# Second mixture of experts: slot lists by one-hot matmuls, block rows by indirect loads, weighted results added into the output

## The diff under test

The slot table in DRAM and its filling go. The slot numbers are split into block and row in the block; one-hot tensors of both, on VectorE, are multiplied on TensorE into a table that names, for each of 56x128 slots, its node and its weight. GpSimd fetches a block's rows by that table from a DRAM copy of the normalised nodes, three blocks ahead. `K.X` is stored to the output early in the stage. A block's results are multiplied by the slot weights on VectorE, and GpSimd adds them with an indirect DMA that adds in memory, each such DMA after the one before has landed; empty slots go to 128 spare rows behind the output. The front part's loops are unrolled, and the router bias is added by a matmul.

```diff
@@ relations @@
-
-            sp.wait_ge(empty_ready, RING_T)
-            for s in range(RING_T):
-                sp.dma_start(K.slots.rearrange("(a s p) d -> p a s d", s=RING_T, p=BLOCK)[:, :, s, :],
-                             empty[:, s:s + 1, :].broadcast_to([BLOCK, SLOT_BLOCKS // RING_T, ROW])).then_inc(K.slots_empty, 16)
             sp.dma_start(K.index1, K.srcf.bitcast(I32)).then_inc(index_stored, 16)
...
                 normalised(u, u)
-            own = K.own_v
-            own.eng = v
-            own.link(nc.vector.memset(empty, 0.0))
-            own.link(nc.vector.tensor_copy(K.nrm[:, 4:5], K.parti[:]))
-            for s in range(RING_T):
-                nc.vector.tensor_scalar(empty[:, s, D:ROW].bitcast(I32), K.nrm[:, 4:5], float(2 * N + s * BLOCK), None, ALU.add).then_inc(empty_ready, 1)
             groups(v, group)
...
@@ experts1 @@
         def _(sp):
             for dst, src in loads:
                 sp.dma_start(dst, src).then_inc(loaded, 16)
-            for dst, src in big:
+            for lo, hi in PARTS:
+                sp.dma_start(K.out3[lo:hi], K.X[lo:hi]).then_inc(x_kept, 16)
+            for dst, src in big[0:2]:
                 sp.dma_start(dst, src).then_inc(loaded_big, 16)
-            sp.wait_ge(scattered, scattered_base + 16 * 2 * NT)
-            for u in range(TURN):
-                sp.dma_start(rows[u], block_of(K.slots, u)).then_inc(rows_in[u], 16)
-            with sp.Fori(1, TURNS) as i:
-                for u in range(TURN):
-                    sp.wait_ge(stored[u], i * 16)
-                    sp.dma_start(rows[u], block_of(K.slots, i * TURN + u)).then_inc(rows_in[u], 16)
-            for u in range(TURN):
-                sp.wait_ge(stored[u], 16 * TURNS)
             for g in range(NG):
-                for k in range(2):
-                    for lo, hi in PARTS:
-                        sp.dma_start(ys_node[lo:hi, k, g * GRP:(g + 1) * GRP, :],
-                                     K.node_ys[k * N:(k + 1) * N, :].rearrange("(p t) d -> p t d", t=NT)[lo:hi, g * GRP:(g + 1) * GRP, :]
-                                     ).then_inc(ys_in[g], 16)
-            for g in range(NG):
-                sp.wait_ge(out_ready, GRP * (g + 1))
+                sp.wait_ge(xs_ready, g + 1)
                 for lo, hi in PARTS:
-                    sp.dma_start(K.out3[lo:hi, g * GRP:(g + 1) * GRP, :], K.X[lo:hi, g * GRP:(g + 1) * GRP, :]).then_inc(out_stored, 16)
-            sp.wait_ge(out_stored, 16 * NG * len(PARTS))
+                    sp.dma_start(K.xn3[lo:hi, g * GRP:(g + 1) * GRP, :], bufs[g % 2][lo:hi]).then_inc(xn_out[g % 2], 16)
+            for dst, src in big[2:4]:
+                sp.dma_start(dst, src).then_inc(loaded_big, 16)
+            sp.wait_ge(added, 16 * SLOT_BLOCKS)
 
         @block.gpsimd
         def _(pool):
 
             nc.gpsimd.iota(K.ranki[:P], pattern=[[0, NT], [-1, E8]], base=E8, channel_multiplier=0).then_inc(consts, 1)
             nc.gpsimd.iota(rowi, pattern=[[1, 128]], base=0, channel_multiplier=0).then_inc(consts, 1)
-            pool.wait_ge(rows_kept, NG)
-            pool.wait_ge(K.slots_empty, 16 * RING_T)
-
-            for k in range(2):
-                pool.wait_ge(slots_ready, k + 1)
-                pool.wait_ge(ids_ready, k + 1)
-                for t in range(NT):
-                    nc.gpsimd.indirect_dma_start(K.slots, bass.IndirectOffsetOnAxis(ap=slot_i[:, k, t:t + 1], axis=0),
-                                                 rows_node[:, t, :], None).then_inc(scattered, 16)
-            with pool.Fori(0, TURNS) as i:
-                for u in range(TURN):
-                    hold(pool, K, y_out, i * TURN + u + 1)
-                    nc.gpsimd.indirect_dma_start(K.node_ys, bass.IndirectOffsetOnAxis(ap=rows[u][:, D:ROW].bitcast(I32), axis=0),
-                                                 K.ys[:, u % RING_T, :], None).then_inc(stored[u], 16)
+            for b in range(2):
+                pool.wait_ge(xn_out[b], 16 * len(PARTS) * len(range(b, NG, 2)))
+            pool.wait_ge(x_kept, 16 * len(PARTS))
+            pool.wait_ge(table_ready, 1)
+
+            def gather(j):
+                nc.gpsimd.indirect_dma_start(K.rows[:, j % RING_T, :], None, K.xn, bass.IndirectOffsetOnAxis(ap=from_i[:, j:j + 1], axis=0)
+                                             ).then_inc(rows_in[j % RING_T], 16)
+            for j in range(RING_T - 1):
+                gather(j)
+            for j in range(SLOT_BLOCKS):
+                if j + RING_T - 1 < SLOT_BLOCKS:
+                    if j > 0:
+                        pool.wait_ge(rowT_psum, j)
+                    gather(j + RING_T - 1)
+                pool.wait_ge(y_out, j + 1)
+                if j > 0:
+                    pool.wait_ge(added, j * 16)
+                nc.gpsimd.indirect_dma_start(K.out, bass.IndirectOffsetOnAxis(ap=to_i[:, j:j + 1], axis=0),
+                                             K.ys[:, j % RING_T, :], None, compute_op=ALU.add).then_inc(added, 16)
 
@@ experts1, scalar @@
+            for t in range(NT):
+                act.wait_ge(xt_psum, t + 1)
+                if t >= GRP:
+                    act.wait_ge(lg_psum, t - GRP + 1)
+                nc.scalar.copy(K.xTs[:, t % GRP].rearrange("p k n -> p (k n)"), PS[:, t % 4, 0:DK * P]).then_inc(xt_free, 1)
...
@@ experts1, tensor @@
+            def logits(t):
+                pe.wait_ge(xt_free, t + 1)
+                lg = PS[:P, 4, t * E8:(t + 1) * E8]
+                for k in range(DK):
+                    nc.tensor.matmul(lg, K.xTs[:, t % GRP, k, :], wr[:, k, :], start=k == 0, stop=False)
+                nc.tensor.matmul(lg, K.ones[0:1, 0:P], br, start=False, stop=True).then_inc(lg_psum, 1)
+            for t in range(NT):
+                if t % GRP == 0:
+                    pe.wait_ge(xs_ready, t // GRP + 1)
+                if t >= 4:
+                    pe.wait_ge(xt_free, t - 3)
+                for k in range(DK):
+                    last_k = nc.tensor.transpose(PS[:, t % 4, k * P:(k + 1) * P], bufs[t // GRP % 2][:P, t % GRP, k * 128:(k + 1) * 128], K.ident[:P, :P])
+                last_k.then_inc(xt_psum, 1)
+                if t >= 2:
+                    logits(t - 2)
+            logits(NT - 2)
+            logits(NT - 1)
 
             pe.wait_ge(picks_ready, 1)
             nc.tensor.matmul(PS[:P, 7, 0:NT * E8], before[:P, 0:P], picked.rearrange("p t e -> p (t e)"), start=True, stop=True)
             nc.tensor.matmul(PS[:P, 7, NT * E8:2 * NT * E8], K.ones[:P, 0:P], picked.rearrange("p t e -> p (t e)"),
                              start=True, stop=True).then_inc(prefix_psum, 1)
-            pe.wait_ge(slots_ready, 3)
+            for c in range(2 * NT):
+                if c % NT == 0:
+                    pe.wait_ge(onehots_ready, c // NT + 1)
+                last_c = nc.tensor.matmul(PS[:, 6, 0:2 * SLOT_BLOCKS], in_row[:, c, :], ids_weights[:, c].rearrange("p a j -> p (a j)"),
+                                          start=c == 0, stop=c == 2 * NT - 1)
+            last_c.then_inc(table_psum, 1)
+            pe.wait_ge(experts_ready, 1)
 
             def transposed(i, u):
 
-                s = u % TURN
-                pe.wait_ge(rows_in[s], 16 * (i + 1 + u // TURN))
-                if i is not None and not (isinstance(i, int) and i * TURN + u < 2):
+                s = u % RING_T
+                pe.wait_ge(rows_in[s], (i * (TURN // RING_T) + u // RING_T + 1) * 16)
+                if not (isinstance(i, int) and i * TURN + u < 2):
                     pe.wait_ge(rowT_ready, i * TURN + u - 1)
                 for k in range(DK):
-                    last_k = nc.tensor.transpose(PS[:, u % 2, k * 128:(k + 1) * 128], rows[s][:, k * 128:(k + 1) * 128], K.ident[:])
-                last_k.then_inc(xt_psum, 1)
+                    last_k = nc.tensor.transpose(PS[:, u % 2, k * 128:(k + 1) * 128], K.rows[:, s, k * 128:(k + 1) * 128], K.ident[:])
+                last_k.then_inc(rowT_psum, 1)
...
@@ experts1, vector @@
-                    nc.vector.tensor_tensor(tile_of(lgs, g * GRP + u), PS[:P, 4 + u % 3, 0:E8], brB, ALU.add).then_inc(lg_free, 1)
...
-            def front(g, buf, first):
-
-                if not first:
-                    v.wait_ge(xt_psum, g * GRP)
-                    hold(v, K, rows_kept, g - 1)
...
+            for g in range(NG):
+                buf = bufs[g % 2]
+                if g >= 2:
+                    v.wait_ge(xt_psum, (g - 1) * GRP)
+                    v.wait_ge(xn_out[g % 2], 16 * len(PARTS) * (g // 2))
+                for u in range(GRP):
+                    t = g * GRP + u
+                    own.step(nc.vector.tensor_scalar(buf[:P, u], K.X[:P, t, :], K.rstd[:P, t:t + 1], K.nmr[:P, t:t + 1], ALU.mult, ALU.add))
                 own.settle()
                 own.link(nc.vector.tensor_tensor(buf[:P], buf[:P], spread_group(gamma_beta[:, 0:D]), ALU.mult))
```

(158 more changed lines are left out.)

23 lines of the change are left out of this document (8 added, 15 removed).

## The computation

```python
def _L1_ffn_ref(x, gamma, beta, Wr, br, W1, b1, W2, b2):
    ...
    mu = jnp.mean(x, axis=-1, keepdims=True)
    var = jnp.mean(jnp.square(x - mu), axis=-1, keepdims=True)
    xn = (x - mu) * jax.lax.rsqrt(var + EPS) * gamma + beta
    logits = jnp.einsum('bsd,de->bse', xn, Wr) + br
    top_vals, top_idx = jax.lax.top_k(logits, K)
    w = jax.nn.softmax(top_vals, axis=-1)
    w_full = jnp.einsum('bsk,bske->bse', w, jax.nn.one_hot(top_idx, E, dtype=w.dtype))
    y = jnp.zeros(x.shape[:-1] + (DOUT,), x.dtype)
    for e in range(E):
        h = jax.nn.gelu(jnp.einsum('bsd,dh->bsh', xn, W1[e]) + b1[e], approximate=False)
        y_e = jnp.einsum('bsh,hd->bsd', h, W2[e]) + b2[e]
        y = y + y_e * w_full[..., e, None]
    return y
...
    x = x + _L1_ffn_ref(_layernorm(x, axis=-1)[None], ...)[0]
    return x
```

## Baseline

| | |
|---|---|
| time, median of 3 (lowest to highest) | 3130.21 us (3129.6 to 3138.97) |
| the profiled execution: its time, its span | 3118.63 us, 3116.8 us |
| busy share of the span: PE, DVE, ACT, POOL | 37%, 41%, 15%, 57% |
| from the start of the front part's window to the end of the span | 2715 to 3117 us |
| chain of waits, largest shares by line in this stage | PE L1697 3%, PE L1680 3%, POOL L1587 2%, PE L1653 1%, DMA arena<-node_ys 1% |

### One profiled run, no edit

One profiled execution on the slowest core, in us unless ns is written; L12 is line 12 of the kernel. 1 busy time (PEld: TensorE's weight loads), 2 busy tenths in 40 slices (PEclk: granted clock), 3 DMA queues, 4 the chain that ended last, 5 costly groups with the idle time before them and its releaser, 6 DMA issues. The chain is left out here.

```text
span 3116.8 us, 31251 instructions
## 1 busy us (share of the span) xinstructions
PE 1164.9 (37%) x4890; PEld 797.3 (26%) x4891; DVE 1263.6 (41%) x2768; ACT 468.0 (15%) x1463; POOL 1766.4 (57%) x1821
## 2 busy tenths in 40 slices
PE   4560891000455006988971011000008200042994
PEld 3120560000222005973451011000004100041994
DVE  7533333333444345452223343333334433650224
ACT  3230110000111003442221011000001000321441
POOL 3777777777677751000027777777776776325331
PEclk9775555555677556998996555555557655555997
DMA  7666666666566631008456666666665665232225
GB/s 234 212 205 208 208 206 211 206 210 207 179 211 206 209 115 55 0 0 195 145 170 208 206 208 208 210 208 208 208 206 189 209 207 184 72 123 76 72 71 152
DMA packets 211532, 530.94 MB, mean 170 GB/s; under 512 B 73619, under 2 KB 91295, under 8 KB 208237
## 3 DMA queue, kind: packets, MB, share of 16 engines
q1 hardware_dynamic: 119346, 284.95, 27.5%
q0 software_dynamic: 92144, 245.53, 26.1%
HBM read 264.20 MB, written 266.05 MB: 170 GB/s over the span
## 5 line engine op out<-in xcount | busy, mean ns | idle before, releaser
L357 POOL DMA_INDIRECT G<-htab,index_sb x808 | 775.6, 960 | 652.1 <-DMA index_sb<-index 409.9
L357 POOL DMA_INDIRECT G<-btab,index_sb x808 | 776.5, 961 | 269.3 <-issue 206.9
L370 DVE SCALAR_TENSOR_TENSOR G<-G,keep 128x256 f32<-128x256 f32 x808 | 391.4, 484 | 604.1 <-DMA G<-htab,index_sb 579.6
L370 DVE SCALAR_TENSOR_TENSOR G<-G,pen 128x256 f32<-128x256 f32 x808 | 391.3, 484 | 592.8 <-DMA G<-btab,index_sb 567.5
L1183 PE MATMUL PS<-arena,xTs 128*125 128x512 f32 x400 | 178.7, 602 | 8.5 <-ACT arena L1155 8.5
L1336 PE MATMUL PS<-ident,arena 128*128 128x128 f32 x1 | 0.5, 474 | 454.2 <-DVE arena L1371 454.2
L1592 POOL DMA_INDIRECT node_ys<-ys,XT x56 | 68.7, 1227 | 149.8 <-DVE ys L1830 149.8
L612 PE MATMUL PS<-arena 128*128 128x256 f32 x8 | 3.8, 651 | 335.5 <-DVE nrm L667 335.5
L1336 PEld LDWEIGHTS PS<-ident,arena 128*128 128x128 f32 x1 | 0.2, 184 | 454.5 <-DVE arena L1371 454.5
L387 PE MATMUL PS<-ident,G 128*128 128x128 f32 x4 | 1.3, 434 | 306.6 <-DVE G L370 306.6
L1697 PE MATMUL PS<-xTs,G 128*128 128x128 f32 x896 | 110.3, 277 | 0.0
(11 more groups left out here) (355 smaller groups left out, 2214.2 us busy)
## 6 DMA issues: line engine op xcount, KB each, us to landing
hist<-G SPq DMA_DIRECT2D x404, 512.0 KB
htab<-arena SPq DMA_DIRECT2D x25, 896.0 KB
G<-btab,index_sb POOLq DMA_INDIRECT x808, 2.9
G<-htab,index_sb POOLq DMA_INDIRECT x808, 2.9
arena<-in_ffn_W_dram SPq DMA_DIRECT2D x2, 4096.0 KB
slots<-ys SPq DMA_DIRECT2D x4, 1799.0 KB, 30.8
XT<-slots SPq DMA_DIRECT2D x56, 128.5 KB, 2.0
arena<-node_ys SPq DMA_DIRECT2D x10, 560.0 KB
```

Source lines behind the costliest of these rows:

```text
L357: nc.gpsimd.indirect_dma_start(K.G[:, s, :], None, L.table, bass.IndirectOffsetOnAxis(ap=K.index_sb[:, s:s + 1], axis=0)).then_inc(K.lande ...
L370: nc.vector.scalar_tensor_tensor(K.G[:, s, :], K.G[:, (s - 1) % RING, :], L.factor[:, bass.ds(i * RING + s, 1)], K.G[:, s, :], L.op0, L.op ...
```

## A guess before measuring

The prediction expected stores in the loop nearly hidden under TensorE's 3.74 us a block. It summed 3130 - 51 (ahead of the loop) - 35 (tail) + 8 (loop) = 3052 us and predicted 3055 us, between 3034 and 3112.

## Timing with the edit

New time over old: 1.0096, so slower.

The time went from 3131.34 us (median of 6, the three known before among them, 3128.67 to 3138.97) to 3166.26 us (median of 6, 3152.16 to 3170.16): a ratio of 1.0096 with a 95% interval of 1.0073 to 1.0119. The kernel became slower, by 30 us by the ratio and 35 us by the medians. The profiled execution took 3156.36 us, its span is 3154.5 us, 37.7 us more than the span before.

A forecast was written before the change was run, and what follows sets the result against it.

The forecast's parts named there:

- The gains ahead of the loop: Between last routing result and first block matmul: some 86 us go, 28 us replace them; 51 us saved after the front part's 7.
- The part of it worked out from sizes: VectorE's one-hot tensors, three of 125x2800 and two of 125x3200: 14,800 elements a partition, 17 us.
- The table products: 50 table matmuls on TensorE ahead of the loop, about 0.21 us each at clock 0.50, half hidden: 5 us.
- The front part: Stores of normalised rows queue behind output preload and first weights, 7.4 MB at 191 GB/s; third group waits: 7 us.
- The tail: Final 40 us of reading back, weighting and storing results: all but the last store's landing goes, 35 us saved.
- The earlier stage: The fill of the slot table, taken from an earlier stage, counted as nearly nothing.
- The loop: 56 blocks, 3.74 us each before; with the change 3.7 to 4.0 us a block, 8 us more in all.
- GpSimd's two instructions: In the loop GpSimd also issues a gather: two instructions of about 1.2 us, said to fit in 3.74 us.
- the term for the adding store: Each waits for the one before; plain 2.7 us landing plus 0.3 issue; adding expected at 3.7 to 4.0 us a block.
- The way to the other side that the prediction named: Adding store lands in about 5 us, 5.3 us a block, some 90 us more, loop ends at 3134; slower given 0.10.

## Looking back

### Why the prediction was wrong

The prediction was 3055 us; the change gave 3166 us, 35 us more than before instead of 75 less. The main cause is the order of GpSimd's instructions: the gather of block j+3 stands behind the adding store of block j-1, which waits for that block's results, and TensorE then waits for the gather. One turn through store, gather, transposes, products and VectorE takes 10.45 us and brings two blocks, 5.2 us each; over the whole loop a block took 5.35 us instead of 3.67. With nothing changed but the gather moved one block forward in that order the kernel took 3108 us, 58 us less; moved one block back it took 3547 us.

**The gains ahead of the loop: right in kind, a little large.** The prediction replaced 86 us between routing and the first block matmul by 28 us. Cut at the last logits, the stretch to the first block fell from 101.2 to 48.8 us, by 52 instead of 58. The part of it worked out from sizes held: one-hot tensors of 3.1 and 3.5 us each for 3.3 and 3.7 expected, with the last of the five hidden. The table products were mis-sized: 5 us were given, half of their work being taken as hidden, and all of their 13.8 us stand in the chain of waits. The 0.21 us had been read from rows that count instructions, and the 50 products are 100 instructions.

**The front part: the wait about right, another term left out.** It said that the stores of normalised rows would queue behind 7.4 MB and hold up the third group, and gave 7 us; the front part became 16.8 us longer. VectorE waited 14.4 us for the buffer, but TensorE, which set the end of this part, waited only 8.7 us, since it still had the first groups to work through. The other half has nothing to do with the queue: the router bias had become a product for each of 25 tiles, 14.5 us of TensorE's time at a granted clock of 0.50, and the prediction had no term for it. From first transposes to last logits TensorE needed 44.4 us without the wait, for 34.2 before. That the 7 us came near the 8.7 is in part luck. 7.4 MB at 191 GB/s are 39 us (it said 37), but the 191 GB/s were a mean over a window in which the DMA engines' busy share was 0.50. From 2725 to 2753 us their busy share was 0.93 and they moved 319 GB/s, and the first group's rows had landed 27 us after the preload was issued.

**The tail: nearly right.** Of the 40 us in which results were read back, weighted and stored, 35 were to go, and 29 went: from the issue of the last store to the end of the span it was 38.0 us and is 8.6.

**The earlier stage: the prediction counted the dropped filling of the slot table as nearly nothing, and some 10 us were gained.** Between the last gather of the first layer and the first of the second 496.3 us had passed (1110.3 to 1606.6); without the fill of the slot table it was 486.6 us (1115.3 to 1601.9).

**The loop: the step that failed, in two places.** The prediction said that GpSimd's two instructions fit in 3.74 us and that an adding store would take 3.7 to 4.0 us a block, 8 us for the whole loop; it cost 98.

First, it counted GpSimd's work (two instructions of 1.2 us; it was 1.6 + 1.0 us of 5.35) and not what each instruction stands behind. This is the larger place and was not among its rivals: with the adding and the waits between stores both taken away and the gathers left where they were, a block still took 5.01 us. That a gather stands behind a store that waits for results was to be read in the diff. In the 10.45 us turn only 4 us are TensorE's; the rest is VectorE, the issue of the store and the gather's landing.

Second, the term for the adding store was mis-sized: it lands in 3.8 us, and 0.8 us pass to the next issue, not 0.3, so 4.6 us. Under the cycle this hardly showed; alone, with the gathers moved forward, it is the limit, at 4.60 us a block. With plain stores that wait for each other in just the same way the kernel took 3054 us and 3.69 us a block: the longer landing is the cost, not the waiting. Nor is it the scattered rows, as the plain stores of the kernel before went to scattered rows and landed in 2.7 us. The Trainium skill, "DMA: Bandwidth & Descriptors", section "Rules for kernel authors", says that an accumulating DMA reads its destination and writes it later, and that a further access of the same bytes has to wait for its semaphore. The traces agree with the first half as far as durations can: 3.8 us for the store that adds against 2.6 for the plain one. The Trainium skill, "DMA: Bandwidth & Descriptors", section "Anatomy of one DMA — SWDGE (gpsimd) path", gives about 2.0 us plus the bytes over 436 GB/s, by which I estimate 2.3 us for a block of 128 KB. The plain stores measured 2.6 to 2.7 us and the adding ones 3.8, and these decide.

The two causes overlap: taking away only the adding and its waits gave 45 us, moving only the gathers 58 us, and both 116 us. The 45 us contain 13 us ahead of the loop. For the gathers alone the profiled executions differ by 44 us, less than the medians, so these figures are good to some 10 us. The prediction's 3.74 us a block for the loop before should be 3.77 by its own division, and 3.67 from transposes to transposes; this changes nothing.

The way to the other side that the prediction named was an adding store that takes 5 us to land and so sets 5.3 us a block. That is close to the block time measured (5.35), but the mechanism was another: an adding store landed in 3.8 us, and the landings alone would have set 4.6. A block time that agrees with a rival is no evidence for it; the list of what each store waited for (47 times VectorE, 9 times the store before) was.

### What to carry to other kernels

Where one engine issues both the loads and the stores of a pipeline in its program's order, write down for block b which store its load stands behind and what that store waits for, then go round: that loop's duration divided by the number of blocks it spans is a floor on the block time, however idle every engine looks. With the same four buffers, moving the load past one more store was worth 44 to 58 us here. And price a store that adds in memory by its landing plus the step to the next issue: here 3.8 + 0.8 us, which has to stay below what a block takes elsewhere if such stores must follow each other. Small work moved to another engine needs a term too: the bias products, moved from VectorE to TensorE, cost about as much of the front part as the wait that had been foreseen.

### What the runs showed beside that

- The time from the start of the issue to the landing of an indirect store of 128 rows of 1 KB is 2.6 to 2.7 us plain and 3.8 us adding, and its issue on GpSimd 1.1 to 1.2 against 1.6 us.
- In all programs with adding stores also the unchanged gathers of the earlier stages, the same instructions hundreds of microseconds ahead, were slower: medians of 953, 957, 953 and 953 ns, against 947, 946, 946 and 949 ns in the four programs without, by one profiled execution of each. Those 4 to 11 ns are some 6 to 18 us over 1616 gathers; it goes with the 5 us that the changed kernel was late at the stage's start in spite of the shorter earlier stage, and with the 9 to 13 us by which the last stage began earlier than in the changed kernel when the stores were plain (2712.1, 2712.9 and 2716.7 us instead of 2725.5). The runs show that they go together, not why.
- The slowest order, with the gather moved one block back, also lost clock: with TensorE busy in 316 of 650 us its granted clock was 0.70 on the mean, between the levels of 1.2 and 2.4 GHz, where the loop had 0.96 in the changed kernel and 0.99 before, and the stall grew with it: 12.4 us a block instead of the 10.7 reckoned, and in one turn of its chain of waits TensorE's pieces took 6.7 us instead of 4.0.
